# Routing weights of a mixture of experts: DMA through an HBM scratch instead of selector products, experts paired 16 apart

### What does this kernel compute?

```python
aff = sigmoid(x @ Wr + br)                       # T x 32
top_v, top_i = top_k(aff, 8)
top_w = top_v / (sum(top_v) + 1e-9)
w_full = zeros(T, 32); w_full[t, top_i] = top_w
shared = (silu(x @ Wg_s + bg_s) * (x @ Wu_s + bu_s)) @ Wd_s + bd_s
gate = silu(einsum('th,ehi->eti', x, Wg) + bg)   # e = 32, h = 128, i = 64
up = einsum('th,ehi->eti', x, Wu) + bu
down = einsum('eti,eih->eth', gate * up, Wd) + bd
y = shared + einsum('te,eth->th', w_full, down)
```

### What was edited?

The selector products and their operand are taken out, and with them the high and low copies of the routing weights and of the down bias. The transposed weights (32 experts x 256 tokens, float32) are copied to SBUF as before, stored to a scratch tensor in HBM, and read back with each expert's row repeated over its 64 partitions, in two chunks per lane (4 and 12 pairs). `weigh` reads its factor from SBUF. A pair consists of experts u and u + 16 instead of 2u and 2u + 1, so that each half of the partitions reads contiguous rows of the scratch. The buffers of the read weights share the memory of the cross-attention keys.

```diff
-        w_bank = [bank[2], bank[3]]
...
-        KB = [sb(f"KB{i}", [P, LANES * NB, 4, P], F32R) for i in range(XG)]
+        KBS = sb("KBS", [P, XG, LANES * NB, 4, P], F32R)
+        KB = [KBS[:, gi, :, :, :] for gi in range(XG)]
...
-        SEL = KB[0][:, :, :, :].rearrange("p b j k -> p (b j) k")[0:2 * E, :, :]
+        W_ROWS = [nc.dram_tensor(f"w_rows{i}", (E, LW), F32, kind="Internal").ap() for i in range(LANES)]
+        WB = [KBS[:, 2 * l:2 * l + 2, :, :, :].rearrange("p g b j k -> p (g b j k)").rearrange("p (u s) -> p u s", s=LW)
+              .bitcast(F32) for l in range(LANES)]
         WR = [sb(f"WR{i}", [P, E], F32R) for i in range(2)]
-        BD = [sb(f"BD{i}", [2 * E, D], F32R) for i in range(2)]
...
-        WS = lanes("WS", [P, NB, 2 * E], F32R)
-        WT = lanes("WT", [2 * E, LW], F32R)
+        WT = lanes("WT", [P, LW])
...
+        W_CHUNKS = [(0, 4), (4, NP)]
...
             for l in range(LANES):
+                sp.wait_ge(r_wt[l], 1)
+                sp.dma_start(W_ROWS[l], WT[l][0:E, :]).then_inc(w_rows[l], 16)
+                sp.wait_ge(w_rows[l], 16)
+                sp.wait_ge(b_st, LANES * XG * NB if l else (XG + 2) * NB)
+                for done, (a, b) in zip(w_all[l], W_CHUNKS):
+                    for h in range(2):
+                        rows = W_ROWS[l][h * NP + a:h * NP + b, :].rearrange("(o u) s -> o (u s)", o=1)
+                        sp.dma_start(WB[l][h * FI:(h + 1) * FI, a:b, :].rearrange("p u s -> p (u s)"),
+                                     rows.to_broadcast([FI, (b - a) * LW])).then_inc(done, 16)
+            for l in range(LANES):
...
+                for l in range(LANES):
+                    pool.memset(WT[l][:, :], 0.0).then_inc(set_wt, 1)
...
-                act.activation(WT[l][:, :], lane_t[l][0:2 * E, :], ACT.Copy).then_inc(r_wt[l], 1)
+                act.wait_ge(set_wt, LANES)
+                act.activation(WT[l][0:E, :], lane_t[l][0:E, :], ACT.Copy).then_inc(r_wt[l], 1)
 
...
-            def selector(half):
-
-                act.wait_ge(ld_id, 16)
-                act.wait_ge(b_st, (XG + 1) * NB)
-                n = NP // 2
-                act.activation(SEL[:, half * n:(half + 1) * n, :].rearrange("p u (e c) -> p (u e) c", e=2),
-                               consts[0:2 * E, P + half * 2 * n:P + (half + 1) * 2 * n].unsqueeze(2)
-                               .to_broadcast([2 * E, 2 * n, FI]), ACT.Copy).then_inc(sel_ok, 1)
...
-                done(dve.tensor_tensor(wfull[l][:, :, :], wsel[l][:, :, :],
-                                       wsum[l][:, :].unsqueeze(2).to_broadcast([P, NB, E]), ALU.mult))
-                done(dve.tensor_copy(WS[l][:, :, 0:E], wfull[l][:, :, :]))
-                dve.tensor_tensor(WS[l][:, :, E:2 * E], wfull[l][:, :, :], WS[l][:, :, 0:E].bitcast(F32),
-                                  ALU.subtract).then_inc(r_w[l], 1)
+                dve.tensor_tensor(wfull[l][:, :, :], wsel[l][:, :, :],
+                                  wsum[l][:, :].unsqueeze(2).to_broadcast([P, NB, E]), ALU.mult).then_inc(r_w[l], 1)
...
             def weigh(n):
-                u = STEPS[n][1]
+                l, u = STEPS[n]
                 if u != SHARED:
-                    k = weighted_before(n)
-                    dve.wait_ge(f_w, k + 1)
+                    chunk = next(i for i, (a, b) in enumerate(W_CHUNKS) if a <= u - 1 < b)
+                    dve.wait_ge(w_all[l][chunk], 32)
                     dve.wait_ge(f_t, n + 1)
-                    dve.tensor_tensor(hid[n % 4], upm[n % 3], w_bank[k % 2][:, 0:LW],
-                                      ALU.mult).then_inc(f_h, 1)
+                    dve.tensor_tensor(hid[n % 4], upm[n % 3], WB[l][:, u - 1, :], ALU.mult).then_inc(f_h, 1)
 
...
                 dve.tensor_copy(WR[0][:, :], of(rt, RT, "wr")).then_inc(rt_hi, 1)
-                dve.tensor_copy(BD[0][:, :], of(rt, RT, "bd")[0:2 * E, :]).then_inc(rt_hi, 1)
-                dve.wait_ge(rt_hi, 2)
+                dve.wait_ge(rt_hi, 1)
                 dve.tensor_tensor(WR[1][:, :], of(rt, RT, "wr"), WR[0][:, :].bitcast(F32),
-                                  ALU.subtract).then_inc(rt_lo, 1)
-                dve.tensor_tensor(BD[1][:, :], of(rt, RT, "bd")[0:2 * E, :], BD[0][:, :].bitcast(F32),
                                   ALU.subtract).then_inc(rt_lo, 1)
...
-                    last = pe.transpose(lane_t[l][0:2 * E, b * P:(b + 1) * P], WS[l][:, b, :].bitcast(F32), ident[:, :])
+                    last = pe.transpose(lane_t[l][0:E, b * P:(b + 1) * P], wfull[l][:, b, :], ident[:, :])
...
-            def weights(n):
-
-                l, u = STEPS[n]
-                if u == SHARED:
-                    return
-                k = weighted_before(n)
-                pe.wait_ge(r_wt[l], 1)
-                if k == 0:
-                    pe.wait_ge(sel_ok, 2)
-                    pe.wait_ge(b_exp, LANES * XG * NB)
-                if k >= 2:
-                    pe.wait_ge(f_h, k - 1)
-                pe.matmul(w_bank[k % 2][:, 0:LW], SEL[:, u - 1, :], WT[l][:, :], start=True,
-                          stop=True).then_inc(f_w, 1)
...
                     pe.wait_ge(r_wt[l], 1)
-                    for part in BD:
-                        pe.matmul(dst, part[:, :], WT[l][:, :], start=False, stop=False)
+                    pe.matmul(dst, of(rt, RT, "bd"), WT[l][:, :], start=False, stop=False)
...
             def expert_step(n):
                 gate_up(n)
-                weights(n)
                 if n >= 3:
                     down(n - 3)
...
-        t[:, 1:] = w.transpose(1, 0, 2).reshape(D, NP, 2, FI)
+        t[:, 1:] = w.reshape(2, NP, D, FI).transpose(2, 1, 0, 3)
...
-    down[:, 1:] = a["L0_ffn_Wd"].reshape(NP, P, D).transpose(1, 0, 2)
+    down[:, 1:] = a["L0_ffn_Wd"].reshape(2, NP, FI, D).transpose(0, 2, 1, 3).reshape(P, NP, D)
...
-                  "down_b": a["L0_ffn_bd_s"].reshape(D, 1), "bd": np.tile(a["L0_ffn_bd"], (2, 1))})
-
```

More of the change, by code:

```diff
@@ L102, in lane_tiles @@
             return lane_t[l].rearrange("p (b s) -> p b s", b=NB)[:, :, 0:w]
-        consts = sb("consts", [P, P + E])
+        consts = sb("consts", [P, P])
         ident = consts[:, 0:P]
@@ L211, in decoder_layer @@
         ld_rt = sem("ld_rt")
-        sel_ok = sem("sel_ok")
+        set_wt = sem("set_wt")
         ld_raw = sems("ld_raw", 3)
@@ L295, in decoder_layer @@
         r_wt = sems("r_wt")
+        w_rows = sems("w_rows")
+        w_all = [sems(f"w_all{i}_") for i in range(LANES)]
         f_gu = sem("f_gu")
@@ L298, in decoder_layer @@
         f_t = sem("f_t")
-        f_w = sem("f_w")
         f_h = sem("f_h")
@@ L708, in _ @@
             normed_out(0, 1)
-            selector(0)
             queries_hi(7)
@@ L712, in _ @@
             exp_scores(5, 1)
-            selector(1)
             outputs_out(1, 0)
@@ L1266, in logits @@
             def logits(l):
-                pe.wait_ge(rt_lo, 2)
+                pe.wait_ge(rt_lo, 1)
                 pe.wait_ge(xt_lo[l], 3)
@@ L1529, in paired_bias @@
         t = np.zeros((NU, P), f32)
-        t[1:] = v.reshape(NP, P)
+        t[1:] = v.reshape(2, NP, FI).transpose(1, 0, 2).reshape(NP, P)
         t[SHARED, 0:FI] = shared
@@ L1539, in lay_out @@
                   "up_b": paired_bias(a["L0_ffn_bu"], a["L0_ffn_bu_s"]),
-                  "down_b": a["L0_ffn_bd_s"].reshape(D, 1), "bd": np.tile(a["L0_ffn_bd"], (2, 1))})
-    const = np.concatenate([np.eye(P, dtype=f32), np.tile(np.eye(E, dtype=f32), (P // E, 1))], axis=1)
+                  "down_b": a["L0_ffn_bd_s"].reshape(D, 1), "bd": a["L0_ffn_bd"]})
+    const = np.eye(P, dtype=f32)
     return {"const": const, "fold": fold, "att": att, "xat": xat, "rt": rt,
```

### What does the profiler show before the change?

The page is one execution under the profiler, slowest core; times in us unless marked ns, Lnnn a source line. Parts: engine busy times, 40 slices in busy tenths (PEclk is TensorE's granted clock), DMA queues, the critical chain, the costliest instruction groups (busy, mean ns, idle before and its releaser), DMA issues.

```text
span 147.1 us, 3515 instructions; the slowest of 8 cores (143.7 to 147.1 us)
## 1 busy us (share of the span) xinstructions
PE 130.9 (89%) x1311; PEld 103.6 (70%) x1311; DVE 101.0 (69%) x257; ACT 86.1 (59%) x182; POOL 60.7 (41%) x91
## 2 busy tenths in 40 slices
PE   7799987688769988999998999999979999999971
PEld 2235965567559767978777777888858787888850
DVE  1265899997995567697887867675886554565621
ACT  3044997969947521678495774545954463545531
POOL 7256369930670104185001025274144533454450
PEclk9965999999975555559999999999999999999996
DMA  4899800000000160000000000000000001000001
GB/s 65 196 286 326 297 13 0 4 2 7 0 4 0 30 279 0 0 4 0 0 0 7 0 4 0 0 0 2 4 0 0 0 0 36 7 0 0 0 0 36
DMA packets 2416, 5.92 MB, mean 40 GB/s; under 512 B 224, under 2 KB 1632, under 8 KB 2016
## 3 DMA queue, kind: packets, MB, share of 16 engines
q1 hardware_dynamic: 2400, 5.71, 13.2%
HBM read 5.45 MB, written 0.26 MB: 39 GB/s over the span
## 4 chain that ended last, share of the span: by engine, by line
PE 63%; DVE 24%; issue 4%; DMA 4%; ACT 3%; POOL 0%; POOLq 0%; SPq 0%; DVEq 0%; ACTq 0%
PE bank L1071 14%; PE bank L1073 9%; PE bank L1072 9%; PE bank L1308 6%; PE bank L1077 5%; PE bank L1243 4%; PE bank L1091 4%; DMA fold<-fold_in 4%; DVE expf L777 3%; PE bank L1223 3%; DVE phi L784 3%; PE bank L1261 2%; DVE negm L831 2%; PE bank L1174 2%; DVE os_flat L784 1%
## 5 line engine op out<-in xcount | busy, mean ns | idle before, releaser
L562 ACT ACTIVATE phi<-bank,rt 128x256 f32<-128x256 f32 x34 | 16.1, 474 | 22.9 <-PE bank L1073 22.9
L428 POOL TENSOR_TENSOR KS<-expf,HMK 128x256 fp32r<-128x256 f32 x18 | 13.2, 734 | 24.4 <-ACT HMK L573 24.4
L895 DVE SCALAR_TENSOR_TENSOR upm<-bank,rt,phi 128x256 f32<-128x256 f32 x22 | 10.6, 484 | 12.3 <-ACT phi L562 12.2
L428 POOL TENSOR_TENSOR KS<-expf,HC 128x256 fp32r<-128x256 f32 x16 | 11.8, 735 | 14.4 <-ACT HC L573 14.4
L1071 PE MATMUL bank<-XTH,CH 128*128 128x256 f32 x32 | 10.9, 340 | 3.8 <-DVE os_flat L784 2.1
L1308 PE MATMUL bank<-WT,KB 64*128 64x256 f32 x32 | 12.3, 384 | 0.0
L831 DVE TENSOR_REDUCE negm<-bank 128x4 f32<-128x512 f32 x16 | 10.3, 682 | 2.6 <-PE bank L1223 2.6
L542 ACT ACTIVATE PT<-bank 128x512 f32<-128x512 f32 x16 | 8.9, 594 | 4.7 <-PE bank L1243 4.6
L518 ACT ACTIVATE KB<-KS,xat 128x512 fp32r<-128x512 f32 x16 | 10.7, 714 | 1.3 <-DVE KS L817 1.3
L905 DVE TENSOR_TENSOR expf<-upm,bank 128x256 f32<-128x256 f32 x22 | 9.3, 421 | 2.3
L1071 PE MATMUL bank<-XTH,GATE 128*128 128x256 f32 x34 | 10.6, 312 | 0.1
(11 more groups left out here) (175 smaller groups left out, 391.7 us busy)
## 6 DMA issues: line engine op xcount, KB each, us to landing
raw_gate<-gate_in SPq DMA_DIRECT2D x1, 1088.0 KB, 11.0
raw_up<-up_in SPq DMA_DIRECT2D x1, 1088.0 KB, 13.8
raw_gate<-down_in SPq DMA_DIRECT2D x1, 1088.0 KB, 5.1
xat<-xat_in SPq DMA_DIRECT2D x1, 775.5 KB, 7.9
fold<-fold_in SPq DMA_DIRECT2D x2, 192.0 KB, 5.1
X<-x_in SPq DMA_DIRECT2D x2, 128.0 KB, 4.0
ctxT<-ctx_in SPq DMA_DIRECT2D x1, 256.0 KB, 8.8
out<-XB SPq DMA_DIRECT2D x2, 128.0 KB, 1.9
```

The source lines that it names most:

```text
L428: pool.tensor_tensor(HL[n % 4], hid[n % 4], HH[n % 4].bitcast(F32), ALU.subtract).then_inc(f_hl, 1)
L562: act.activation(silu[n % 3], gu_bank[n % 2][:, 0:LW], ACT.Silu, bias=of(rt, RT, "gate_b")[:, u:u + 1]).then_inc(f_s, 1)
L895: dve.scalar_tensor_tensor(out=dst, in0=gu_bank[n % 2][:, LW:2 * LW], scalar=of(rt, RT, "up_b")[:, u:u + 1], in1=silu[n % 3], op0=ALU.add, ...
```

### What were the times without the change?

| | |
|---|---|
| time, median of 3 (range) | 147.85 us (146.75 to 148.89) |
| profiled execution, span of the slowest core | 147.1 us (cores 143.7 to 147.1) |
| TensorE matmul / weight load busy | 130.9 us (89%) / 103.6 us (70%) |
| VectorE / ScalarE / GpSimd busy | 101.0 us (69%) / 86.1 us (59%) / 60.7 us (41%) |
| selector product, L1308 | 32 matmuls, mean 384 ns |
| granted clock in the expert stage (85 to 140 us) | 1.00 |

### What happened to the run time?

New time over old: 1.0229, so slower.

The changed kernel takes 151.87 us (median of 4 runs, 150.41 to 154.28) against 147.93 us before: a ratio of 1.0229, 95% interval 1.0178 to 1.0279. It is slower by 2.3%; the interval leaves open whether it is by more than 2%. In the profiled execution (151.43 us) the slowest core spans 149.7 us; the cores now lie between 142.4 and 149.7 us, where they lay between 143.7 and 147.1 us. The metric is the slowest core, so this wider spread counts too.

A forecast was written before the change was run, and what follows sets the result against it. The prediction took TensorE to set the pace of the expert steps, with VectorE nearly level. Its sum was 147.85 - 9.5 + 2 - 0.5 = about 140 us, stated as 140.5 us, 8 times in 10 between 137 and 145.5.

The forecast's parts named there:

- TensorE sets the pace, and without the selector product a step takes 1.06 us instead of 1.57 us: Expert stage: dropping the selector product takes 0.40 and 0.10 us off each TensorE step; 19 lane 1 steps save 9.5 us.
- VectorE needs 1.01 us per step, level with TensorE: Expert stage: VectorE needs 1.01 us of each step, less with back-to-back starts, so the gain ends nearly level with TensorE.
- The weights arrive 5 us after they are transposed, and all of them within about 10 us: HBM round trip: store at most 1.9 us, then 2 MB about 8 us; first weighing some 5 us after transposed weights.
- Lane 1 hides most of this and loses 1.5 to 2 us: Lane 1: five steps of work cover most of the wait for the weights; 1.5 to 2 us are lost.
- the 7.5 us of the sum (9.5 less 2): Lane 1: 9.5 us saved over 19 steps, from hidden step 14 to 33, less 2 us of waiting for the weights.
- Lane 0 comes out even: Lane 0: nothing covers the wait, TensorE stands still after step 3, and the twelve steps come out even.
- 0.5 us saved ahead of the experts, next to nothing of it by the missing selector builds: Before each transpose: two fewer small VectorE instructions give 0.45 us per lane; missing selector builds on ScalarE give little.
- The slow side, reads at half the assumed rate, stalls of 6 to 8 us per lane and a time of about 152 us: Half-rate broadcast reads: second chunk 14 to 16 us after the weights, about 152 us; slower by over 2% given 0.10.

### Why was the prediction wrong?

140.5 us was forecast, with 137 to 145.5 us as the range; 151.87 us was measured. The main cause is the time that the routing weights take through HBM and back: without the transfers the kernel took 137.28 us, so they cost 14.6 us (15 us by the ratios to the kernel before), more than the 8% (about 12 us) that the rest of the change gained.

- **TensorE sets the pace, and without the selector product a step takes 1.06 us instead of 1.57 us: right for TensorE.** With neither transfers nor an SBUF operand in the weighing, a step took 1.08 us and the kernel 133.30 us, a tenth less than before (ratio 0.900).
- **VectorE needs 1.01 us per step, level with TensorE: wrong for the changed kernel.** The duration was taken from a weighing whose factor lay in PSUM (420 to 422 ns each). With the factor in SBUF the same instruction takes 561 ns in the mean of its larger group in the changed kernel, up to 1,006 ns without the transfers. Taking the factor from SBUF instead of PSUM cost 3 to 4 us (137.28 against 133.30 us, ratios 0.920 and 0.900). In the changed kernel the last six steps, without a wait for a transfer and at a granted clock of 1.00, took 1.22 us each on the slowest core ((143.20 - 135.89) / 6).
- **The weights arrive 5 us after they are transposed, and all of them within about 10 us: wrong; this term of the sum was mis-sized most.** The first weighing began 8.3 us after the copy of the transposed weights in the mean of the cores, 9.9 us on the slowest; there, all of lane 0 had landed only after 17 us. The store was 1.5 to 3.3 us, against 1.9 us assumed at most. The reads of a lane's 2 MB took 11.8 to 14.6 us from the first issue, against 8 us assumed from a load of 1,088 KB into 128 partitions. The change reads into 64 partitions at a time. With one transfer into 128 partitions the rate rose from 208 to 370 GB/s on one core (in the fullest 3 us of each core and lane, from 225 to 279 up to 344 to 434 GB/s), and the wait for the reads fell by 5.4 us; giving each partition rows of its own did not change the rate. So the row from which the rate was borrowed had another shape than the transfer it stood for.
- **Lane 1 hides most of this and loses 1.5 to 2 us: wrong.** Lane 1 waited 2.7 us for its first chunk and 2.5 us for its second. The forecast reckoned with a wait at the first only. With slower steps besides, the time from lane 1's weights to the end fell by 1.4 us instead of the 7.5 us of the sum (9.5 less 2).
- **Lane 0 comes out even: wrong.** It took 29.6 us instead of 24.0 us. Without transfers it took 20.5 us, so the transfers cost 9.1 us there and 5.7 us in lane 1.
- **0.5 us saved ahead of the experts, next to nothing of it by the missing selector builds: too little.** The weights of lane 0 were ready 2.5 us earlier (80.8 against 83.3 us in the mean of the cores, one execution of each kernel). Work of 2.1 us on ScalarE (the selector builds) and 0.8 us on VectorE (the split of the down bias) is gone there, besides the two small instructions. Which of it gave the 2.5 us, and how much of them is chance, was not tried.
- **The slow side, reads at half the assumed rate, stalls of 6 to 8 us per lane and a time of about 152 us: this is close to what happened.** The 2 MB took 11.8 to 14.6 us instead of 8, all of lane 0 was there 13.8 to 17.2 us after the weights where 14 to 16 us had been said, and the stalls were 7.7 us in lane 0 and 5.2 us in lane 1 in the mean. It had been given a chance of 1 in 10. Its condition named both the 64 partitions and the one row that they share; the partitions count and the shared row does not. The rows in hand, loads into all 128 partitions, could neither confirm nor exclude it. That the time fits so well is partly luck, since neither the slower weighing nor the earlier weights were in it.

Gain and loss, by kernels measured: everything but transfers and the SBUF operand, -10.0% (ratio 0.900); the SBUF operand, +2.0% (0.920); store, reads and waits, +10.3% (1.023).

The clock of TensorE is no large cause. After the standstill between 85 and 90 us the granted clock was 0.50 from 90 to 95 us, the lower of the two levels (1.2 GHz). With spare products in the waits it stayed at 1.00 there on the same core, and the time did not fall: 152.66 us, the same ratio of 1.023. In the mean of the cores the time from lane 1's weights to the end fell by 0.7 us and that from lane 0's weights to lane 1's rose by 0.9 us, so a small price of the clock is not excluded: the spare products outlast the wait on some cores and cost time themselves.

### What carries over to other kernels?

A product on the busiest engine that is replaced by a transfer must be weighed against the whole way round, each leg by a row of the same shape: store, issue, first chunk and last chunk, each against the moment at which its data is first needed. Where work follows at once, as in lane 0, every microsecond of that way is paid. Take a transfer's rate only from transfers that reach as many partitions, and an instruction's duration only from one whose operands lie in the same memories and beside the same work of the other engines.

### What did the runs show of the hardware?

**Transfers into 64 partitions ran at about 0.6 of the rate of those into 128, with the DMA engines as busy.** In the changed kernel one core moved 208 GB/s at a DMA share of 0.98, another 236 GB/s at 1.07. With one transfer into 128 partitions for each chunk it was 370 GB/s at 0.94. In the fullest 3 us of each core and lane the figures are 225 to 279 GB/s against 344 to 434 GB/s. The bytes that reach SBUF, the scratch and the point in the kernel are the same; the wide transfers read the rows of 16 experts only. Two transfers into 64 partitions, for the lower and the upper half and issued one after the other, did not make up for it. The Trainium skill, SBUF — State Buffer, section "Door 1: The DMA port swizzle", states that partitions 0 to 63 reach only 8 of 16 ports, and its section "Can I just issue two DMAs to hit both halves?" that two transfers on the two halves serialize. The runs agree: two transfers on the two halves, issued one after the other, moved at most 279 GB/s.

**VectorE and GpSimd hold each other up when VectorE reads two operands from SBUF.** The changed kernel's timeline on its slowest core, the weighing of VectorE (L909) beside GpSimd (L445, the low part of the split):

```profile
137.86 0.42 DVE L909 TENSOR_TENSOR expf<-upm,KBS 128x256 f32<-128x256 f32 x1
137.89 0.99 POOL L445 TENSOR_TENSOR KS<-expf,HC 128x256 fp32r<-128x256 f32 x1 [0.81 <-ACT HC L591]
...
138.84 1.68 POOL L445 TENSOR_TENSOR KS<-expf,HMK 128x256 fp32r<-128x256 f32 x2
...
139.98 0.82 DVE L909 TENSOR_TENSOR expf<-phi,KBS 128x256 f32<-128x256 f32 x1
```

At 137.86 us VectorE starts first and takes its usual 0.42 us; GpSimd, starting 0.03 us later, takes 0.99 us instead of 0.73 us. At 139.98 us GpSimd is at work until 140.52 us, and VectorE takes 0.82 us. So the one that comes second is held up until about the end of the other's instruction. On this core 13 of the 32 weighings took longer than 0.5 us; GpSimd was at work at the start of each, and each ended 0.27 to 0.29 us after GpSimd did. With the factor in PSUM (and without the transfers), a weighing that starts while GpSimd is at work takes its 0.42 us as well, and both keep their durations: 420 to 422 ns for VectorE, 736 and 738 ns in the mean for GpSimd. The Trainium skill, SBUF — State Buffer, section "Who interferes with whom", says that an instruction of VectorE with two SBUF inputs contends with one of GpSimd that reads SBUF. The runs agree, at a price of 3 to 4 us in 137.
